# Second attention: score products on half rows of the array, two units in a row

**Profile.** How to read it: one execution, slowest core, us unless ns; L and a number is a source line. 1 busy time by engine, 2 the same in 40 slices (tenths; PEclk the granted TensorE clock), 3 DMA queues, 4 the chain that set the end, 5 groups by cost and what they waited for, 6 DMA issues and landing times. The chain is left out here.

```text
span 836.8 us, 11728 instructions
## 1 busy us (share of the span) xinstructions
PE 767.3 (92%) x4089; PEld 573.2 (69%) x4090; DVE 615.5 (74%) x1208; ACT 391.3 (47%) x599; POOL 115.3 (14%) x95
## 2 busy tenths in 40 slices
PE   6989999999999992899499999899999999999998
PEld 4777787888787871565388888666565666665876
DVE  6867887777757948697857323389988889898646
ACT  2443243333223414466532203765634888886463
POOL 2000000000000004011445001434530013000010
PEclk9999999999999998799599999999999999999999
DMA  5672321220401253999320302000000000010002
GB/s 188 163 243 79 103 74 54 77 64 8 142 0 51 101 180 117 284 376 306 109 101 1 101 1 86 15 1 2 1 3 3 2 1 2 0 57 2 1 1 101
DMA packets 48123, 66.91 MB, mean 80 GB/s; under 512 B 4173, under 2 KB 22365, under 8 KB 48065
## 3 DMA queue, kind: packets, MB, share of 16 engines
q1 hardware_dynamic: 43873, 56.48, 21.0%
q0 software_dynamic: 2384, 6.92, 2.6%
q10 hardware_dynamic: 1808, 2.75, 0.9%
HBM read 56.64 MB, written 9.50 MB: 79 GB/s over the span
## 5 line engine op out<-in xcount | busy, mean ns | idle before, releaser
L1009 PE MATMUL bank<-xT,slot 128*128 128x512 f32 (+1 forms) x248 | 103.3, 416 | 2.7 <-DVE xT L1857 2.3
L1010 PE MATMUL bank<-xT,slot 128*128 128x512 f32 (+1 forms) x248 | 98.5, 397 | 0.0
L1011 PE MATMUL bank<-xT,slot 128*128 128x512 f32 (+1 forms) x248 | 98.0, 395 | 0.0
L1541 ACT ACTIVATE slot<-bank 128x512 fp32r<-128x512 f32 (+3 forms) x60 | 33.7, 586 | 136.2 <-PE bank L1294 51.4
L1009 PE MATMUL bank<-slot 128*128 128x512 f32 (+1 forms) x212 | 82.8, 390 | 3.7 <-DVE slot L1857 3.6
L1011 PE MATMUL bank<-slot 128*128 128x512 f32 (+1 forms) x212 | 81.6, 385 | 0.0
L1010 PE MATMUL bank<-slot 128*128 128x512 f32 (+1 forms) x212 | 81.4, 384 | 0.0
L2395 DVE TENSOR_REDUCE key<-bank 128x2 f32<-128x1024 f32 x64 | 74.5, 1219 | 8.4 <-PE bank L1354 8.3
L1009 PE MATMUL bank<-slot,xT 128*128 128x512 f32 (+1 forms) x192 | 78.3, 408 | 0.6 <-DVE xT L2234 0.5
L1011 PE MATMUL bank<-slot,xT 128*128 128x512 f32 (+1 forms) x192 | 75.9, 395 | 0.0
L1010 PE MATMUL bank<-slot,xT 128*128 128x512 f32 (+1 forms) x192 | 75.7, 394 | 0.0
(11 more groups left out here) (351 smaller groups left out, 1612.9 us busy)
## 6 DMA issues: line engine op xcount, KB each, us to landing
arena<-in_ewT SPq DMA_DIRECT2D x16, 1024.0 KB, 11.8
arena<-in_edge_attr SPq DMA_DIRECT2D x16, 512.0 KB, 4.0
wraw<-in_qkvT SPq DMA_DIRECT2D x3, 1024.0 KB, 5.4
expert_rows<-rows SPq DMA_DIRECT2D x1, 2560.0 KB, 14.1
wraw<-in_L_ffn_expert_b POOLq DMA_DIRECT2D x16, 160.0 KB, 5.8
expert_results<-wraw ACTq DMA_DIRECT2D x16, 160.0 KB, 5.7
xn<-in_x SPq DMA_DIRECT2D x4, 512.0 KB, 6.1
wraw<-in_L_mix_w_qkv SPq DMA_DIRECT2D x2, 1024.0 KB, 7.9
```

What stands on the lines that cost most here:

```text
L1009: pe.matmul(out, L[1], R[0], start=start, stop=False, **kw)
L1010: pe.matmul(out, L[0], R[0], start=False, stop=False, **kw)
L1011: return pe.matmul(out, L[0], R[1], start=False, stop=stop, **kw)
L1541: act.activation(h, src, kw.pop("func", ACT.Copy), **kw).then_inc(hi_done, 1)
```

**Old kernel.**

| what | value |
|---|---|
| time, median of 3 runs | 842.32 us (840.65 to 844.07) |
| span of the profiled execution, first to last instruction (its own device time is not listed apart) | 836.8 us |
| mean granted TensorE clock over the span | 0.971 |
| TensorE matmuls busy | 767.3 us (92%) |
| VectorE busy | 615.5 us (74%) |
| ScalarE busy | 391.3 us (47%) |
| GpSimd busy | 115.3 us (14%) |

**Reference program.**

```python
qw = splat_weights(q)                 # [tokens, 8 heads, 16 splats]
kw = splat_weights(k)
logits = jnp.einsum('bihs,bjhs->bijh', qw, kw) / temp
attn = jax.nn.softmax(logits, axis=2)
out = jnp.einsum('bijh,bjhd->bihd', attn, v).reshape(b, t, d)
return out @ out_w.T
```

**Patch.** The score products of each head contract over its own 50 rows only, 0 to 49 or 64 to 113, as the products L of the logits (L1354) do with 48 rows. The copies and the clearing by GpSimd go, with their three semaphores. The order of steps puts the E of units n and n + 1 next to each other at each even n; the steps of the O stay at their places. All engines follow the new list.

```diff
@@ attention_steps
     for n in range(UNITS + lag):
-        if n < UNITS:
-            steps.append(("E", n))
+        if n % 2 == 0:
+            steps += [("E", k) for k in (n, n + 1) if k < UNITS]
...
-        lone_keys = nc.alloc_sbuf_tensor_at("lone_keys", [P, 2, N], F32R, offset=wraw_at + 4 * C * D)
...
@@ GpSimd
-            pool.memset(f32(lone_keys)[64:128], 0.0).then_inc(keys_zeroed, 1)
-            pool.wait_ge(keys_zeroed, 1)
-            for c in range(PAIRS):
-                finished(pool, "L", c, T - 1, 1)
-                if c >= 2:
-                    finished(pool, "E", 2 * T * (c - 1) - 1)
-                both = slot[3][0:64, c // 2, 2 * (c % 2):2 * (c % 2) + 2, :].rearrange("p a i -> p (a i)")
-                pool.tensor_copy(lone_keys[0:64, c % 2, :], both.bitcast(F32)).then_inc(keys_copied, 1)
-                pool.wait_ge(keys_copied, c + 1)
-                pool.memset(both.bitcast(F32), 0.0).then_inc(keys_alone, 1)
+            finished(pool, "E", 4 * T - 1)
@@ TensorE, step E
                     pe.wait_ge(m_in, 64 * (c + 1))
-                    pe.wait_ge(keys_alone, c + 1)
-                    w, every = slice(jt * P, (jt + 1) * P), slice(0, P)
-                    for b, keys in enumerate((lone_keys[:, c % 2, w], stack(3, c, every, jt * P, (jt + 1) * P))):
-                        ins = pe.matmul(bank[:, bank_of[step] + b, :], keys,
-                                        stack(2, c, every, ih * HALF, (ih + 1) * HALF), start=True, stop=True)
+                    for b in range(2):
+                        r = krows(b, MROWS)
+                        ins = pe.matmul(bank[:, bank_of[step] + b, :], stack(3, c, r, jt * P, (jt + 1) * P),
+                                        stack(2, c, r, ih * HALF, (ih + 1) * HALF), start=True, stop=True)
                     close(ins)
```

More of the change, by code:

```diff
@@ L609, in build @@
         st_ready = sem("st_ready")
-        keys_zeroed = sem("lone_keys_zeroed")
-        keys_copied = sem("lone_keys_copied")
-        keys_alone = sem("keys_alone")
         sq_hi = sem("squares_hi")
```

**Outcome.**

| | before | after |
|---|---|---|
| time, median | 841.87 us (840.65 to 844.07) | 851.14 us (850.95 to 852.46) |
| profiled execution: its own time / span | – / 836.8 us | 851.12 / 849.2 us |
| first to last start of the output products (stage) | 645.23 to 774.66: 129.4 us | 642.68 to 787.05: 144.4 us |

What follows compares the result with a forecast made beforehand. The prediction took TensorE to bound the second attention. Boundary waits of +8.8 us less 5.8 us for half rows gave +3 us, plus about 1 us for VectorE: 846 us, range 837 to 853.

Steps and rivals of the forecast that it cites:

- TensorE bounds the stage: Second attention, 672 to 704 us: TensorE busy 31.91 of 32.00 us, so a shorter TensorE stream would shorten the stage.
- GpSimd's copies lie off the path: GpSimd's copies, which the change removes: claimed to be off the path, with no gain counted for them.
- the two half-row products of a unit run together: Score products of two units: four cost about 0.74 us instead of 0.92; 32 such groups save about 5.8 us.
- the evictions come too late at seven boundaries: Group ends: ScalarE's extra exp and split delay evictions; seven waits of 1.2 to 1.75 us, about 9.5, 0.7 already waited.
- VectorE costs "about 1 us": Second attention: about 1 us added for a VectorE that has little room left.
- The sum: Whole change: +8.8 us of boundary waits - 5.8 us of half-row gain = +3 us, plus about 1 us for VectorE.
- The strongest other way: Boundary waits only replace slack elsewhere, the 5.8 us gain remains: 836.5 us; faster by over 0.5% was given 0.2.

**Why the prediction was wrong in size.**

The main cause of the measured outcome is the order of steps, not the half-row products. In the changed kernel the score products of two units stand together in the list that all engines follow, so that ScalarE and VectorE do the second unit's work ahead of what TensorE needs at the end of a group of eight units: there ScalarE must evict the two output banks before TensorE may begin the next group. TensorE waited 13.0 us on ScalarE's evictions at seven group boundaries (0.7 before) and 3.65 us on VectorE at the end of the stage (0.62 before). With only the order changed, and full-row products kept, the kernel took 858.1 us beside 840.5 for the kernel before on the same chip; with only the half rows, one unit at a time, 845.3; with the changed kernel's evictions and normalising moved ahead of the second unit's work 838.0.

**That TensorE bounds the stage: right. That GpSimd's copies lie off the path: right inside the stage, but about 1.0 us off ahead of it.** In the stage before TensorE was busy 31.91 of 32.00 us, and none of its recorded waits was for GpSimd. But before the stage, at the last logits products that wait for VectorE, one operation of VectorE took 1.53 us instead of 0.75 while GpSimd copied and cleared keys, and TensorE waited 1.50 us for it. The kernel with the new order and GpSimd's copies kept shows the same wait, 1.49 us; the four kernels without the copies 0.51 to 0.53. The prediction put this gain at nothing.

**That the two half-row products of a unit run together: right, but the gain was sized too large.** The prediction took 0.18 us for each pair of units, 5.8 us in all, from the distance of the first product to the next full-row one. It left out that the product behind that is late as well: in the trace after, two full-row products behind the half rows start 0.29 us apart where 0.23 is the rule (687.18 and 687.47). From the last full-row product ahead to the second one behind, six products took 1.27 us, not 1.38, so such a pair saves 0.11 us and 32 pairs, an estimate from this one, about 3.5 us. With the order changed and full rows kept, the stage was 147.4 us long, beside 144.4 with half rows. That difference is not the gain alone, since recorded waits and stretches at the lowered clock differ between the two as well. The Trainium skill, TensorEngine Tiling, section Key Properties, says that tiles work in parallel and that changing the tiling mode drains TensorE. The trace agrees with the first: two halves together take the place of one product. It fits the second: the way in is 0.32 us between starts and the way out 0.29, against 0.23; that a drain is what takes the time no row shows. With half rows and one unit at a time, so twice as many switches, four products (two of them half-row) took 1.04 us against 0.92, and the gain was gone.

**That the evictions come too late at seven boundaries: right in mechanism, too small in size.** Predicted were 1.2 to 1.75 us each and 9.5 in all; measured were 1.57 to 2.78 us and 13.0 in all. The sum took ScalarE as ready when the score products are. But its exponential writes into a ring of three buffers, and VectorE must have formed the remainder that frees one. At an ordinary boundary this holds it up by 0.2 us: it began 0.73 us behind the start of its products (690.10 and 690.83, released by the remainder of another unit), and 0.54 us where it waited for the products alone (656.13 and 656.67). The sixth boundary, the 2.78 us, has nearly half of the 3.5 us that the prediction is short: VectorE had just split a weight for 2.28 us, and the second unit's exponential waited 1.19 us for it. With the evictions alone moved ahead of the second exponential the waits on them fell to 0.4 us and the kernel took 842.0 us: a ratio to before of 1.0025 instead of 1.0129, so about 1.0% or 9 us.

**That VectorE costs "about 1 us": the step that failed most.** No row stood behind that figure: the list of waits that the prediction was made from ended at 766 us, and the stage at 774.66. VectorE has the same list of steps as ScalarE. At the end it formed the remainders of units 62 and 63, 1.22 us each, before it normalised the head that the last transposes need. TensorE stood for 3.65 us, and then ran at a granted clock of about 0.5, its lower level of 1.2 GHz: the stretch from one set of transposes to the next, with twelve output products, took 5.99 us (779.47 to 785.46) where before they took 3.38 (769.63 to 773.01). Against before the wait is 3.0 us longer and the stretch 2.6, together 5.6 us, of which the prediction had one at most. With the normalising moved ahead too the kernel took 838.0 us against 842.0 without, the wait was 1.05 us, and the products behind it ran at the full clock.

**The sum.** In the two profiles the stage grew by 14.9 us: 12.3 us more on evictions, 3.0 at the end, 0.8 us of score products that waited for an exponential, about 3.9 us of lowered clock (2.6 at the end, 1.3 in the first six output products), minus 0.5 us on VectorE's remainders (1.4 instead of 1.9) and about 3.5 us for the half rows: 16.0. Of the 1.1 us that this is too much, the likely source is a set of gaps that no list of waits holds: before, nine output products start about 0.2 us late behind a score product (as from 688.08 to 688.53), 1.9 us in all, and by the same reckoning 0.8 us after. The time of the program rose by less, 9.3 us by the medians. The profiled spans differ by 12.4 us (836.8 and 849.2): 14.9 less the 2.55 us by which the stage began earlier, 1.0 of them the wait that went with GpSimd's copies and 1.5 ahead of everything that the change touches. Where the first logits product starts differs from profile to profile, 536.4 to 540.9 us in six. The other 3 us lie in the kernel before: the spans of the five other profiles are about 2 us below the times of their executions, so that its span of 836.8 us stands for some 839 us, an estimate, and its median is 841.87.

**The strongest other way, 836.5 us by slack that takes up the boundary waits: did not come.** There was hardly any slack to take up: in the stage before, the recorded waits of TensorE came to 3.2 us in all, and after to 18.8. Only with the evictions and the normalising moved did the time come near it, 838.0 us.

**What to carry to other kernels.**

A list of steps that several engines share is a schedule for each of them: when two steps are put together for one engine, look up on every other engine what stood between them and who waits for it, at the ordinary step and above all at the ends of groups. Here two small moves, the evictions and the normalising ahead of the second unit's work, turned a loss of 1.3% into a time 0.16% below the kernel before (95% interval 0.01 to 0.31%). Read the waits up to the end of the stage, too: the dearest single one stood behind the window that the prediction was made from. To price a switch of the array's rows, measure from the last product ahead of it to the second one behind it.

**What the runs showed of the hardware.**

- In these traces the granted clock fell behind some short waits of TensorE and not behind others. Behind 3.65 us of idle TensorE at the end of the stage the changed kernel ran 6.4 us at a granted clock of 0.53, and behind 3.67 us the kernel with only the order changed, on full rows, did so too (0.57 over 6.6 us). That kernel also fell behind 2.70 us at the sixth group boundary (0.52 over 3.4 us), while the changed kernel stayed at 1.00 behind 2.78 us there. At the end of the stage the clock stayed at 1.00 behind 1.05 us, with the evictions and the normalising moved, and behind 0.62 us in the kernel before.
- At the start of the stage the first six output products ran at 0.5 in the changed kernel (642.60 to 645.40 us), behind eight half-row score products with waits between them and 1.55 us of idle time. All four kernels with half rows show this, with 1.54 to 1.55 us idle; the two with full rows, with 1.31 and 1.34 us idle, do not. Which of the two differences counts was not separated; in the changed kernel it costs about 1.3 us.
- One operation of VectorE (scaling 128x512) took 1.53 us instead of 0.75 while GpSimd copied and cleared 64x1024 values, in the two kernels that have the copies; in the four without them all sixteen took 0.74 to 0.75 us. What the two engines contended for no run here separates.
